# A mixed feed-forward and state-space kernel: new order of the engines' calls at both ends and in the half step, and 52 unread products on TensorE

**Profile.** The page is one execution under the profiler, slowest core; times in us unless marked ns, Lnnn a source line. Parts: engine busy times, 40 slices in busy tenths (PEclk is TensorE's granted clock), DMA queues, the critical chain, the costliest instruction groups (busy, mean ns, idle before and its releaser), DMA issues.

```text
span 526.3 us, 7715 instructions
## 1 busy us (share of the span) xinstructions
PE 484.6 (92%) x2591; PEld 281.9 (54%) x2591; DVE 386.3 (73%) x799; ACT 309.2 (59%) x540; POOL 240.5 (46%) x220
## 2 busy tenths in 40 slices
PE   2879976998999999999999999999999999977976
PEld 2446423733666464745484466646574648422855
DVE  4798938688887868686877787777878585927552
ACT  5374935097655877387646764686639761746042
POOL 1232144427282547436462829172835555144233
PEclk9999987999999999999999999999999999988989
DMA  8600000032015200630033201520142004000101
GB/s 295 190 2 2 2 0 0 2 80 42 2 22 141 41 2 1 116 87 2 2 81 81 41 3 21 140 42 2 20 104 41 1 1 82 1 2 0 41 2 41
DMA packets 53817, 23.43 MB, mean 45 GB/s; under 512 B 41728, under 2 KB 52992, under 8 KB 53760
## 3 DMA queue, kind: packets, MB, share of 16 engines
q1 hardware_dynamic: 52944, 21.84, 17.6%
q10 hardware_dynamic: 816, 0.79, 0.5%
HBM read 8.99 MB, written 4.19 MB: 25 GB/s over the span
## 4 chain that ended last, share of the span: by engine, by line
PE 80%; DVE 7%; ACT 6%; issue 3%; POOL 2%; DMA 1%; SPq 0%; DVEq 0%; ACTq 0%
PE q L1739 54%; PE dp L1739 24%; POOL xcl L514 1%; DMA hh<-in_L_ffn_w_gate_dram 1%; DVE xc L1123 1%; PE tp L1633 1%; PE q L1794 1%; DVE x L1109 1%; DVE h L1101 1%; DVE xn L1048 1%; PE q L1633 1%; ACT xc L653 1%; ACT sg L716 0%; DVE wmx L1225 0%; DVE rmx L1266 0%
## 5 line engine op out<-in xcount | busy, mean ns | idle before, releaser
L497 POOL TENSOR_TENSOR hl<-h,hh 128x512 f16<-128x512 f32 x90 | 109.5, 1231 | 108.9 <-ACT hh L724 108.5
L1123 DVE SCALAR_TENSOR_TENSOR xc<-xi,cw,xc 128x512 f32<-128x512 f32 x96 | 80.3, 840 | 7.8 <-ACT xi L742 6.9
L1101 DVE SCALAR_TENSOR_TENSOR h<-sg,hsm,q 128x512 f32<-128x512 f32 x90 | 65.9, 740 | 23.9 <-PE q L1739 12.8
L716 ACT ACTIVATE sg<-q 128x512 f32<-128x512 f32 x90 | 53.3, 595 | 34.9 <-PE q L1739 34.1
L514 POOL TENSOR_TENSOR xcl<-xc,xch 128x512 f16<-128x512 f32 x32 | 45.5, 1428 | 59.8 <-ACT xch L749 59.8
L724 ACT ACTIVATE hh<-h 128x512 f16<-128x512 f32 x90 | 55.7, 626 | 15.8 <-DVE h L1101 15.7
L1739 PE MATMUL q<-xt_Bnext,wih 128*128 128x512 f16 x224 | 59.3, 379 | 0.8 <-ACT xt_Bnext L659 0.7
L1109 DVE SCALAR_TENSOR_TENSOR x<-dp,x 128x512 f32<-128x512 f32 x48 | 33.0, 687 | 34.6 <-PE dp L1739 34.6
L1739 PE MATMUL q<-xt_C,wg 128*128 128x512 f16 x192 | 51.3, 392 | 6.6 <-ACT sg L716 3.1
L1739 PE MATMUL dp<-wo,yu 128*128 128x256 f32 x256 | 56.7, 379 | 0.0
L1739 PE MATMUL dp<-wd,hh 128*128 128x256 bf16 x384 | 52.8, 273 | 0.8 <-ACT hh L697 0.4
(11 more groups left out here) (201 smaller groups left out, 791.4 us busy)
## 6 DMA issues: line engine op xcount, KB each, us to landing
x<-in_L_attn_x_dram SPq DMA_DIRECT2D x8, 512.0 KB, 4.0
out_dram<-x SPq DMA_DIRECT2D x16, 256.0 KB, 2.4
xc<-in_L_attn_in_proj_w_dram SPq DMA_DIRECT2D x1, 1024.0 KB, 11.2
hl<-in_L_ffn_w_up_dram ACTq DMA_DIRECT2D x3, 256.0 KB, 6.0
hh<-in_L_ffn_w_gate_dram SPq DMA_DIRECT2D x3, 256.0 KB, 6.6
hh<-in_L_ffn_w_down_dram SPq DMA_DIRECT2D x1, 768.0 KB, 8.3
yu<-n_L_attn_out_proj_w_dram SPq DMA_DIRECT2D x1, 512.0 KB, 5.2
yu<-in_L_attn_x_proj_w_dram SPq DMA_DIRECT2D x1, 256.0 KB, 11.6
```

The lines of the kernel that those rows point to most:

```text
L497: pool.tensor_tensor(HL[g.hid(k)][:, c, :], H[:, j, :], HH[g.hid(k)][:, c, :], ALU.subtract)\
L716: act.activation(SG[:, (first + c) % 2, :], q[bank][:, :], ACT.Silu, scale=QUANT / XS)\
L1101: dve.scalar_tensor_tensor(out=H[:, first % 3, :], in0=SG[:, first % 2, :], scalar=HSM[:, c:c + 1], in1=q[bank][:, :], op0=ALU.mult, op1=A ...
L1123: dve.scalar_tensor_tensor(out=XC[s][:, m, :], in0=XI[s][:, m, k:k + TILE], scalar=CW[:, m, k:k + 1], in1=XC[s][:, m, :], op0=ALU.mult, op ...
```

**Old kernel.**

- time, median of 3: 528.62 us (527.6 to 529.53)
- profiled execution: 528.05 us, span 526.3 us, mean granted clock 0.981
- TensorE busy: 484.6 us, 92% of the span
- VectorE busy: 386.3 us, 73%
- ScalarE busy: 309.2 us, 59%
- GpSimd busy: 240.5 us, 46%
- chain that ended last: PE 80%, DVE 7%, ACT 6%, issue 3%, POOL 2%, DMA 1%

**Task.**

```
x = x + 0.5 * ffn(layernorm(x))     # x: 2 x 2048 x 256 f32
x = x + ssm(layernorm(x))
x = x + 0.5 * ffn(layernorm(x))

ffn(x): h = silu(x @ wg.T) * (x @ wu.T); return h @ wd.T   # hidden 768, int weights / 127
ssm(x): x_in, z = split(x @ in_proj_w.T)                   # 512 each
        xc = causal_conv(x_in, 4 taps) + conv_b
        dt_r, Bm, _ = split(xc @ x_proj_w.T)               # 16, 128, 128
        delta = clip(softplus(dt_r @ dt_proj_w.T + dt_proj_b), 0.001, 0.1)
        A_bar = exp(delta * A); B_bar = (A_bar - 1) / A * Bm
        h[t] = A_bar[t] * h[t-1] + B_bar[t]                # scan over 2048 steps, 128 states
        y = h @ C_proj_w.T + xc * D
        return (y * silu(z)) @ out_proj_w.T
```

**Modification.** The three tables of TensorE's order and the lists of ScalarE, VectorE and GpSimd are put in another order in the prologue, in the half step, and in the last two tiles. A new step `spin` issues n products of 128x512 into a transpose bank that nobody reads: 9 and 11 in tile 0, 13, 3 and 2 in tile 7, 9 and 5 in the last part C, 52 in all. All other arithmetic is the same. The diff below is cut: further lines of the ScalarE list, and the VectorE and GpSimd lists, are moved likewise.

```diff
-ORDER = (("ix0", "B"), ("ix1", "B"), ("iz0", "B"), ("ix2", "B"), ("iz1", "B"), ("ix3", "B"), ("iz2", "B"),
+ORDER = (("ix0", "B"), ("iz0", "B"), ("ix1", "B"), ("ix2", "B"), ("iz1", "B"), ("ix3", "B"), ("iz2", "B"),
...
-         ("more0", "", -1), ("gate0", "A", -1), ("gate1", "A", -1), ("up0", "A", -1), ("gate2", "A", -1),
+         ("gate0", "A", -1), ("more0", "", -1), ("gate1", "A", -1), ("up0", "A", -1), ("gate2", "A", -1),
...
-         ("ix3", "B", 0), ("iz0", "B", 0), ("gate3", "A", 0), ("iz1", "B", 0), ("iz2", "B", 0), ("up2", "A", 0),
-         ("xp0", "B", 0), ("up3", "A", 0), ("gate4", "A", 0), ("xp1", "B", 0), ("xd0", "B", 0), ("gate5", "A", 0),
-         ("iz3", "B", 0), ("up4", "A", 0), ("up5", "A", 0), ("cp0", "B", 0), ("cp1", "B", 0), ("cp2", "B", 0),
-         ("down00", "A", 0), ("down01", "A", 0), ("cp3", "B", 0), ("down10", "A", 0), ("down11", "A", 0),
-         ("out00", "B", 0), ("out01", "B", 0), ("out10", "B", 0), ("turn0", "Bnext", 0), ("out11", "B", 0),
-         ("turn1", "Bnext", 0))
-
-FINAL = (("ix0", "B", 7), ("iz0", "B", 7), ("ix1", "B", 7), ("ix2", "B", 7), ("iz1", "B", 7), ("turn0", "C", 7),
-         ("ix3", "B", 7), ("iz2", "B", 7), ("turn1", "C", 7), ("iz3", "B", 7), ("gate0", "C", 7), ("up0", "C", 7),
-         ("gate1", "C", 7), ("up1", "C", 7), ("xp0", "B", 7), ("xp1", "B", 7), ("xd0", "B", 7), ("gate2", "C", 7),
-         ("up2", "C", 7), ("gate3", "C", 7), ("up3", "C", 7), ("gate4", "C", 7), ("up4", "C", 7), ("gate5", "C", 7),
-         ("up5", "C", 7), ("cp0", "B", 7), ("cp1", "B", 7), ("cp2", "B", 7), ("cp3", "B", 7), ("down00", "C", 7),
-         ("down01", "C", 7), ("down10", "C", 7), ("down11", "C", 7), ("out00", "B", 7), ("out01", "B", 7),
-         ("out10", "B", 7), ("out11", "B", 7), ("turn0", "C", 8), ("gate00", "C", 8), ("up00", "C", 8),
+         ("ix3", "B", 0), ("iz0", "B", 0), ("iz1", "B", 0), ("gate3", "A", 0), ("iz2", "B", 0), ("up2", "A", 0),
+         ("spin", "9", 0), ("xp0", "B", 0), ("up3", "A", 0), ("xd0", "B", 0), ("gate4", "A", 0), ("gate5", "A", 0),
+         ("xp1", "B", 0), ("iz3", "B", 0), ("spin", "11", 0), ("up4", "A", 0), ("up5", "A", 0), ("cp0", "B", 0),
+         ("cp1", "B", 0), ("cp2", "B", 0), ("down00", "A", 0), ("cp3", "B", 0), ("down01", "A", 0),
+         ("down10", "A", 0), ("down11", "A", 0), ("out00", "B", 0), ("out01", "B", 0), ("out10", "B", 0),
+         ("turn0", "Bnext", 0), ("turn1", "Bnext", 0), ("out11", "B", 0))
+
+FINAL = (("ix0", "B", 7), ("ix1", "B", 7), ("iz0", "B", 7), ("ix2", "B", 7), ("iz1", "B", 7), ("ix3", "B", 7),
+         ("turn0", "C", 7), ("turn1", "C", 7), ("iz2", "B", 7), ("iz3", "B", 7), ("gate0", "C", 7), ("up0", "C", 7),
+         ("gate1", "C", 7), ("up1", "C", 7), ("spin", "13", 7), ("xp0", "B", 7), ("spin", "3", 7), ("xd0", "B", 7),
+         ("xp1", "B", 7), ("spin", "2", 7), ("gate2", "C", 7), ("up2", "C", 7), ("gate3", "C", 7), ("up3", "C", 7),
+         ("gate4", "C", 7), ("up4", "C", 7), ("gate5", "C", 7), ("up5", "C", 7), ("cp0", "B", 7), ("cp1", "B", 7),
+         ("cp2", "B", 7), ("down00", "C", 7), ("down01", "C", 7), ("cp3", "B", 7), ("down10", "C", 7),
+         ("down11", "C", 7), ("out00", "B", 7), ("out01", "B", 7), ("out10", "B", 7), ("out11", "B", 7),
+         ("spin", "9", 8), ("turn0", "C", 8), ("spin", "5", 8), ("gate00", "C", 8), ("up00", "C", 8),
          ("gate01", "C", 8), ("up01", "C", 8), ("gate02", "C", 8), ("up02", "C", 8), ("gate03", "C", 8),
-         ("up03", "C", 8), ("turn1", "C", 8), ("gate04", "C", 8), ("up04", "C", 8), ("gate05", "C", 8),
+         ("up03", "C", 8), ("gate04", "C", 8), ("turn1", "C", 8), ("up04", "C", 8), ("gate05", "C", 8),
...
@@ -795,12 +798,12 @@
                 conv_begin(g, (1,))
                 conv_in(g, (1,))
                 conv_begin(g, (2,))
+                silu_z(g, (1,))
                 conv_in(g, (2,))
-                silu_z(g, (1,))
+                conv_begin(g, (3,))
                 conv_high(g, (0,))
-                conv_begin(g, (3,))
+                split_hi(g, "C", (0, 1))
                 conv_in(g, (3,))
-                split_hi(g, "C", (0, 1))
                 silu_z(g, (2, 3))
...
+                hidden_high(g, "A", (2,))
                 gate(g, "A", (5,))
-                hidden_high(g, "A", (4,))
+                hidden_high(g, "A", (3, 4, 5))
+                rank_in(g)
                 act.preload_act_table_set("natural_log_exp_and_others")
-                hidden_high(g, "A", (5,))
-                rank_in(g)
                 softplus_exp(g)
                 softplus_log(g)
                 decay_relu(g)
+                input_in(g)
                 decay_exp(g)
-                input_in(g)
                 table(ACT.Silu, 4)
                 gate(g, "C", (0, 1))
-                hidden_high(g, "C", (0,))
+                hidden_high(g, "C", (0, 1))
                 gate(g, "C", (2,))
-                hidden_high(g, "C", (1,))
-                gate(g, "C", (3,))
                 hidden_high(g, "C", (2,))
-                gate(g, "C", (4, 5))
+                gate(g, "C", (3, 4))
...
+            act.preload_act_table_set("natural_log_exp_and_others")
             rank_in(start)
-            input_in(start)
-            act.preload_act_table_set("natural_log_exp_and_others")
             softplus_exp(start)
             softplus_log(start)
+            hidden_high(start, "A", (1,))
+            input_in(start)
             decay_relu(start)
             decay_exp(start)
             table(ACT.Silu, 4)
-            gate(start, "A", (4, 5))
-            hidden_high(start, "A", (2, 3))
+            gate(start, "A", (4,))
+            hidden_high(start, "A", (2,))
+            gate(start, "A", (5,))
+            hidden_high(start, "A", (3,))
...
             gate(late, "C", (0, 1))
-            conv_high(late, (2,))
             hidden_high(late, "C", (0,))
+            act.preload_act_table_set("natural_log_exp_and_others")
             conv_high(late, (3,))
-            hidden_high(late, "C", (1,))
             rank_in(late)
-            input_in(late)
-            act.preload_act_table_set("natural_log_exp_and_others")
             softplus_exp(late)
             softplus_log(late)
             decay_relu(late)
+            input_in(late)
             decay_exp(late)
             table(ACT.Silu, 4)
             gate(late, "C", (2, 3))
-            hidden_high(late, "C", (2, 3))
+            hidden_high(late, "C", (1,))
             gate(late, "C", (4,))
-            hidden_high(late, "C", (4,))
+            hidden_high(late, "C", (2, 3, 4))
...
@@ -1721,6 +1729,14 @@
                         ins = turn(tp[part][:, at:at + P], XN[:, b, P * kc:P * (kc + 1)])
                 ins.then_inc(t_full[part], 1)
 
+            def spin(g, n):
+
+                last = NUMBER["turn", *(("C", LAST - 1) if g.h > 0 else ("Bnext", -1))]
+                for kc in range(KD):
+                    pe.wait_ge(t_lo[kc], last + 1)
+                for _ in range(n):
+                    pe.matmul(tp[1][:, :], WIH[:, 0, 0:P], WIH[:, 0, 0:TILE], start=True, stop=True)
+
             def split_waits(g, k, low, back=0):
 
 
@@ -1841,6 +1857,8 @@
                 g = Half(h)
                 if what == "fill":
                     fill(part)
+                elif what == "spin":
+                    spin(g, int(part))
                 elif what[:-1] == "count":
                     count_over(int(what[-1]))
```

More of the change, by code:

```diff
@@ L553, in _ @@
             root(before, "A", 1)
+            cast_down()
             root(start, "A", 0)
             root(start, "A", 1)
-            cast_down()
             hidden_low(before, "A", (0, 1, 2, 3, 4, 5))
@@ L569, in _ @@
             root(late, "C", 1)
-            conv_low(late, (0, 1, 2, 3))
-            hidden_low(late, "C", (0, 1, 2, 3, 4, 5))
+            conv_low(late, (0, 1, 2))
+            hidden_low(late, "C", (0,))
+            conv_low(late, (3,))
+            hidden_low(late, "C", (1, 2, 3, 4, 5))
             gate_y_group(late, 0, 0)
@@ L866, in _ @@
             gate(before, "A", (4,))
-            norm_hi(start, "A", (1,))
             scale_row(2)
             scale_row(3)
-            hidden_high(before, "A", (2,))
             scale_row(4)
-            hidden_high(before, "A", (3,))
+            norm_hi(start, "A", (1,))
+            fill("d0")
+            hidden_high(before, "A", (2, 3))
             gate(before, "A", (5,))
-            fill("d0")
             fill("d1")
@@ L878, in _ @@
             fill("d2")
+            hidden_high(before, "A", (4,))
             scale_row(7)
-            hidden_high(before, "A", (4,))
             fill("i0")
@@ L891, in _ @@
             norm_hi(before, "Bnext", (0, 1))
+            gate(start, "A", (2,))
             fill("c0")
             fill("o0")
-            gate(start, "A", (2,))
             conv_begin(start, (0,))
@@ L902, in _ @@
             conv_in(start, (2,))
-            hidden_high(start, "A", (0,))
             conv_begin(start, (3,))
```

(105 more changed lines are left out.)

4 lines of the change are left out of this document (1 added, 3 removed).

**Outcome.** New time over old: 0.9687, so faster.

The changed kernel takes 511.98 us (median of 4, 510.71 to 513.12) against 528.42 us before (527.6 to 529.53): a ratio of 0.9687, 95% interval 0.9656 to 0.9718, or 16.4 us less.

A forecast was written before the change was run, and what follows sets the result against it. TensorE was taken to set the pace, 59.87 us busy of 60 in the middle, with gains only at the ends. Terms 5 + 4 + 1 + 1 - 2 = 9 us, taken as 8, gave 520.5 us, range 515 to 527.

The forecast's parts named there:

- The term for the unread products: Unread products in tile 0, tile 7 and the last part: 3 us of clock gained, less 2 us of overhang.
- the new order of the half step can take nothing there: In the middle, TensorE is 59.87 us busy of 60, so reordering gains nothing and can only open a wait.
- 5 us for tile 0: Tile 0: starting the state-space chain about 5 us earlier removes 4 us of waits and gains 1 us from the clock.
- 4 for tile 7: Tile 7: starting the chain about 3 us earlier removes 3 us of wait and gains 1 us of clock.
- 1 for the last part's clock: Last tile: the 2.80 us wait for xn stays, but unread products remove the clock loss behind it, about 1 us.
- 1 for the prologue: The load-bound prologue gives perhaps 1 us.
- 2 for products that overhang their waits: The 52 unread products cost at most 0.26 us each, 13 us in all, nearly all inside waits; 2 us charged.
- one more us off for caution: Whole kernel: the sum of 9 us is taken as 8, since the engines feeding TensorE are close behind.
- The dt product ahead: Tiles 0 and 7: xd0 ahead of xp1 starts the state-space chain earlier, removing 4 and 3 us of waits.
- The clock term: Less half-clock running behind waits: 1 us in tile 0, 1 us in tile 7, about 1 us in the last tile.
- The strongest way to end slower: ScalarE's new half-step order opens 2 us of wait in each of six half steps, 12 us: about 532.5 us; slower 0.10.

**Why the prediction was wrong.**

The direction and the main mechanism held, the size did not: the prediction gave 520.5 us, 8 less, in a range of 515 to 527; measured were 511.98 us, 16.4 less. Two steps failed. The term for the unread products was too small by 3.3 us, and "the new order of the half step can take nothing there" was false by 3.0 us. The main cause of the gain is the dt product run ahead of the B product in the first and the last tile, 7.0 us by itself.

The sum of the prediction was 5 us for tile 0 and 4 for tile 7 (7 of waits and 2 of clock), 1 for the last part's clock, 1 for the prologue, less 2 for products that overhang their waits, and then one more us off for caution. Built up step by step on the chip, the gain is: 7.0 us from the dt product run ahead of the B product (527.8 to 520.8 us with that alone), 4.3 us from the 52 unread products (to 516.5), 1.5 us from what else is new outside the half step (to 515.0 with the half step kept old, a difference within the intervals), and 3.0 us from the half step (to 512.0). The 0.6 us that are missing to 16.4 lie between two measurements of the kernel before, 527.8 and 528.4 us.

- **The dt product ahead is the main cause. Its total was right, its parts only roughly.** The prediction had it take away the waits for ScalarE of 4.03 us in tile 0 and 3.13 us in tile 7, 7 us in all. Alone, with ScalarE's copy of B put behind the softplus as it needs, it gave 7.0 us; with the unread products in both kernels it gave 5.7. In the traces the waits between the rank product and the first product that reads the scan fell by 2.7 us in tile 0 (from 1.58 and 4.03 to 2.90) and by 2.5 us in tile 7 (from 3.13 and 0.74 to 0.69 and 0.68), 5.2 us and not 7. These two stretches became shorter by more than that, from 18.60 to 13.21 us and from 17.40 to 13.69. The rest, 3.9 us, is the same products run at a higher clock, and 1.7 us of it, in tile 0, lies ahead of anything that the move can change: there the clock fell in the profiled execution of the kernel before and did not in the other, by chance. Put back in the changed kernel, the dt product cost 8.2 us, but that is too much for its place alone, as 11 unread products then ran behind a wait of 4.18 us and not in it, and took 3.70 us at half clock.
- **The unread products were mis-sized: the terms were 3 us of clock less 2 us of overhang, the runs show 4.2 to 4.3 us net.** Without them the new order took 516.2 us in place of 512.0; with them added to the moved dt product, 516.5 in place of 520.8; in the order of the kernel before they gave 5.6 us. The larger half of the miss is the overhang, of which nothing was found. With 9 of them in tile 0 the stretch around the wait for the converted input took 4.77 us and 4.75 without, and in the last part the wait for the normalized tile ended 9.87 us behind the start of the output projection and 9.88 without. 29 products gave 511.2 us and 52 gave 512.0, the same within the intervals, and only 104 cost time, 5.9 us more. The price of 0.26 us each came from the length of a row, whose end is modelled; back to back they start every 0.216 us. The clock term was too small as well: added to the moved dt product they made tile 0 1.1 us shorter, tile 7 1.3 and the last part 2.1, 4.5 us in place of 3. The last part's share varies with the execution: from the output projection of tile 7 to the last products it is 28.3 to 28.5 us in the ten profiles with 29 to 66 unread products, and 29.4, 30.0 and 30.6 in the three without. The Trainium skill says, in "Perfetto Trace Analysis", section "Matmul Optimizations", that matmuls should run back to back in batches, since the engine's power follows its use. The trace agrees: four products of 256 columns took 1.06 us behind a wait and 0.60 us behind one filled with unread products.
- **"The new order of the half step can take nothing there" was wrong.** With the old half step in the changed kernel the time was 515.0 us, 3.0 more, and the period, from the start of a product to that of the same product one half step later, 56.42 us and not 56.02. The step that failed took 59.87 us busy of 60 for a full engine. The ends of matmuls in the trace are modelled, and a product that starts late against the one before it can hide its wait inside the other's row: before, the first product that reads the scan started 1.16 us behind the start of the four products ahead of it (260.91 against 259.75), and in the changed kernel 0.87 us. The cause was one call of VectorE, the statistics of two blocks, which stood ahead of the decay product and now stands behind it. Put back alone, it made the period 56.49 us and the time 514.7 us, in one execution.
- **The strongest way to end slower** was that ScalarE's new order opens waits of 2 us in each half step. None opened: the period fell, and TensorE is busy 60.00 us of the 60 in which it was 59.87.
- **The prologue** was given 1 us. The transposes of the second norm start at 51.3 us in the mean of the four profiles with the old prologue (50.8 to 51.7) and at 50.0 us in that of the nine with the new one alone (49.5 to 50.9): 1.2 us. That fits the term, but the prologue was not undone by itself.
- **The caution of 1 us** for engines close behind was not needed.

So of the 8.4 us of the miss 3.3 are the products (4.3 for 1), 3.0 the half step, 1.0 the caution, 0.5 the moves outside the half step (1.5 for 1) and 0.6 the kernel before; the last two are within the intervals.

**What to carry to other kernels.**

Where the longest engine waits on a chain through other engines, put the product that starts the chain ahead of all that does not feed it: here two moved entries in TensorE's table, with one copy on ScalarE moved to match, gave 7 us of 528. Price a wait with the half-clock stretch behind it, and try a few unread products in it, about as long as the wait; half as many did as well here, and twice as many cost. Look where they stand when the order around them changes: behind the wait and not in it, 11 of them took 3.70 us. A busy share of 99.8% in the middle does not mean that order no longer matters: compare the period of the step before and after, as 0.4 us a step adds up. And read a gain in one trace against more than one execution, since a fall of the clock that came by chance can be worth 1.7 us.

**What was not expected of the hardware.**

- The clock does not fall behind every wait of the same length. Behind 1.96 us of wait at the same place in half step 1 it went to 0.50 in the changed kernel's profiled execution and stayed at 1.00 in that of the kernel with 29 products. Behind 2.90 us of wait in tile 0 the same eight products took 2.85 us from start to start of the next with the dt product moved alone, and 1.87 us in the new order without unread products. That the new order without products spread over 512.8 to 517.7 us for that reason is likely but not shown: its four executions had mean clocks of 0.990, 0.987, 0.977 and 0.977 at 515.2, 512.8, 517.2 and 517.7 us, and only the first has a trace.
- With 5 and 6 unread products in tile 0, where the changed kernel has 9 and 11, a wait of 1.60 us was left behind the second group, and the window from 60 to 90 us still stood at 1.00. It is one execution, and by the point above no proof that it was these products that held the clock.
